# Reordering the copies out of a shared PSUM slot, and moving the low halves of the pair features from VectorE to GpSimd

**Profiler page.** One profiled execution on the slowest core, in us unless ns is written; L12 is line 12 of the kernel. 1 busy time (PEld: TensorE's weight loads), 2 busy tenths in 40 slices (PEclk: granted clock), 3 DMA queues, 4 the chain that ended last, 5 costly groups with the idle time before them and its releaser, 6 DMA issues. The chain is left out here.

```text
span 7520.7 us, 98927 instructions
## 1 busy us (share of the span) xinstructions
PE 5556.8 (74%) x25873; PEld 2344.8 (31%) x25873; DVE 5993.3 (80%) x6424; ACT 4372.4 (58%) x5647; POOL 4668.3 (62%) x2209
## 2 busy tenths in 40 slices
PE   1102028888888888888888888888888888886877
PEld 1101013333333333333333333333333333332555
DVE  4234139999999999989999999999899999996444
ACT  3224126667666676666666666676666666664111
POOL 1122137777777787777777777777777777774000
PEclk6555569999999999999999999999999999997666
DMA  6776755555555555555555555555555555554010
GB/s 147 176 190 164 207 160 152 157 160 165 164 158 158 157 161 160 158 156 163 160 162 164 166 163 164 158 166 161 160 160 160 159 158 162 163 160 132 20 29 22
DMA packets 303806, 1140.45 MB, mean 152 GB/s; under 512 B 36941, under 2 KB 67892, under 8 KB 288756
## 3 DMA queue, kind: packets, MB, share of 16 engines
q1 hardware_dynamic: 303220, 1133.75, 51.4%
HBM read 797.41 MB, written 343.39 MB: 152 GB/s over the span
## 5 line engine op out<-in xcount | busy, mean ns | idle before, releaser
L757 PE MATMUL f_slots<-f_wq,f_wk 108*128 108x384 f16 x13828 | 3108.9, 337 | 575.7 <-DVE f_prod L983 244.3
L983 DVE SCALAR_TENSOR_TENSOR f_prod<-f_slots,f_prod 128x768 f32<-128x768 f32 x2592 | 2458.9, 949 | 263.9 <-PE f_slots L757 230.4
L983 DVE SCALAR_TENSOR_TENSOR f_expo<-f_slots,f_expo 128x768 f32<-128x768 f32 x2592 | 2455.5, 947 | 138.7 <-PE f_slots L757 67.8
L1017 POOL TENSOR_TENSOR f_expo<-f_expo,f_last 128x768 f32<-128x768 f32 x865 | 1596.3, 1845 | 1237.4 <-ACT f_last L876 1237.4
L757 PEld LDWEIGHTS f_slots<-f_wq,f_wk 108*128 108x128 f16 x13828 | 1075.3, 99 | 2778.6 <-DVE f_expo L983 978.5
L1023 POOL TENSOR_TENSOR f_prod<-f_prod,f_expo 128x768 f32<-128x768 f32 x864 | 1826.1, 2114 | 28.3 <-issue 22.4
L876 ACT ACTIVATE f_last<-f_slots 128x768 f32<-128x768 f32 x865 | 699.4, 809 | 811.9 <-PE f_slots L757 811.8
L748 PE MATMUL f_slots<-f_ex 98*128 98x384 f16 x5190 | 1044.9, 339 | 113.1 <-ACT f_last L876 56.4
L869 ACT ACTIVATE f_prod<-f_slots 128x768 f32<-128x768 f32 x865 | 701.8, 811 | 693.5 <-PE f_slots L757 691.2
L883 ACT ACTIVATE f_pow<-f_prod,f_r 128x768 f32<-128x768 f32 x864 | 803.4, 930 | 137.9 <-POOL f_prod L1023 137.9
L774 PE MATMUL f_av_ps<-f_pow,f_vv 128*17 128x384 f32 x3456 | 745.9, 511 | 138.9 <-ACT f_pow L887 137.6
(11 more groups left out here) (131 smaller groups left out, 3125.5 us busy)
## 6 DMA issues: line engine op xcount, KB each, us to landing
f_wq<-s_feat SPq DMA_DIRECT2D x195, 648.0 KB
f_wk<-s_feat SPq DMA_DIRECT2D x195, 648.0 KB
s_feat<-f_part SPq DMA_DIRECT2D x396, 288.0 KB, 5.2
f_uu<-s_qtrig SPq DMA_DIRECT2D x301, 216.0 KB
f_vb<-s_qtrig SPq DMA_DIRECT2D x301, 216.0 KB
f_uu<-s_ktrig SPq DMA_DIRECT2D x297, 216.0 KB
f_vb<-s_ktrig SPq DMA_DIRECT2D x297, 216.0 KB
f_odd<-s_qpows SPq DMA_DIRECT2D x66, 576.0 KB
```

The source lines that it names most:

```text
L757: mm = nc.tensor.matmul(slots[:, slot, k, 0:QC], wk[:, par, pair, kt], wq[:, par, pair, q], start=True, stop=True)
L983: nc.vector.scalar_tensor_tensor(limb, slots[:, CHAIN_SLOTS[c % 2], :, 0:QC], GNORM, limb, ALU.mult, ALU.mult).then_inc(chained, 1)
L1017: nc.gpsimd.tensor_tensor(expo[:, w % RING], expo[:, w % RING], last[:], ALU.mult).then_inc(joined, 1)
```

**Starting point.**

| | before |
|---|---|
| median of 3 runs | 7538.61 us |
| profiled execution, its own time | 7522.49 us |
| its span | 7520.7 us |
| granted TensorE clock, mean | 0.875 |
| VectorE busy | 5993.3 us (80%) |
| TensorE matmul busy | 5556.8 us (74%) |
| GpSimd busy | 4668.3 us (62%) |
| ScalarE busy | 4372.4 us (58%) |
| the same v load, one pair of heads apart | issued at 3405.97 and 3587.73 us |

**Reference program.**

```python
diff = q[:, :, :, None, :] - k[:, :, None, :, :]
near0 = jnp.abs(diff) < 1e-08
safe = jnp.where(near0, jnp.float32(1.0), diff)
s = jnp.where(near0, R, jnp.sin(R * safe) / safe)
score = jnp.prod(s, axis=-1)
a4 = score ** 4
attn = a4 / (jnp.sum(a4, axis=-1, keepdims=True) + EPS)
out = jnp.einsum('bhqk,bhkd->bhqd', attn, v)
```

**Patch.** Three things. The shared slot takes exponent, last pair, first pair, in place of exponent, first pair, last pair; so the join needs only the first two, and the chain of VectorE starts with `expo`. The low half of a feature tile is made by GpSimd as a plain subtraction, in the step after the next tile's multiply; for that ScalarE first scales the product in place, in a unit of its own, and makes the high half one step later. The exponent jobs and the even powers stand in other steps. Of the diff:

```diff
 JOBS = {17: (2, 0, 0), 18: (2, 0, 1), 20: (2, 0, 2), 21: (2, 1, 0), 23: (2, 1, 1), 24: (2, 1, 2),
-        26: (3, 0, 0), 0: (1, 0, 1), 2: (1, 0, 2), 3: (1, 1, 0), 5: (1, 1, 1), 6: (1, 1, 2)}
+        0: (1, 0, 0), 1: (1, 0, 1), 2: (1, 0, 2), 3: (1, 1, 0), 4: (1, 1, 1), 5: (1, 1, 2)}
 JPH = 2 * NQ
-EVENS = {2: (1, 1), 15: (2, 0), 19: (2, 1), 24: (3, 0)}
-EARLY = JPH + 1
+EVENS = {2: (1, 1), 14: (2, 0), 20: (2, 1), 26: (3, 0)}
 ROUNDS = (2, 1)
...
         out_stored = [sem("f_out_stored0"), sem("f_out_stored1")]
-        multiplied, high, rest, evened = sem("f_multiplied"), sem("f_high"), sem("f_rest"), sem("f_evened")
+        multiplied, lifted, high, rest, evened = sem("f_multiplied"), sem("f_lifted"), sem("f_high"), sem("f_rest"), sem("f_evened")
         chain_filled, exponent_filled, first_filled, last_filled = (sem("f_chain_filled"), sem("f_exponent_filled"),
...
                                 exponent_part(0, side, i, k)
-                    for k in range(2):
-                        exponent_part(1, 0, 0, k)
                     def head_ready(h, m, par):
...
                                 head_ready(2 * j + 2, j + 1, 0)
-                            pe.wait_ge(last_copied, u + 1)
+                            pe.wait_ge(first_copied, u + 1)
                             exponent_fill(ahead)
...
                             pe.wait_ge(exped, u + 2)
-                            pair_fill(ahead, 0, AHEAD_SLOT).then_inc(first_filled, 1)
+                            pair_fill(ahead, PAIRS - 1, AHEAD_SLOT).then_inc(last_filled, 1)
                             chain_fill(j, w, 2)
...
                             chain_fill(j, w, 3)
-                            pe.wait_ge(first_copied, u + 2)
-                            pair_fill(ahead, PAIRS - 1, AHEAD_SLOT).then_inc(last_filled, 1)
+                            pe.wait_ge(last_copied, u + 2)
+                            pair_fill(ahead, 0, AHEAD_SLOT).then_inc(first_filled, 1)
                             chain_fill(j, w, 4)
...
                     pe.wait_ge(exped, 1)
+                    pair_fill(0, PAIRS - 1, AHEAD_SLOT).then_inc(last_filled, 1)
+                    pe.wait_ge(last_copied, 1)
                     pair_fill(0, 0, AHEAD_SLOT).then_inc(first_filled, 1)
-                    pe.wait_ge(first_copied, 1)
-                    pair_fill(0, PAIRS - 1, AHEAD_SLOT).then_inc(last_filled, 1)
                     step(0, True)
...
-                    def split_high(g, tile):
+                    def scale_up(g, tile):
...
                         act.wait_ge(multiplied, TILES * g + tile + 1)
+                        nc.scalar.activation(uu[:, slot, :], uu[:, slot, :], ACT.Copy, scale=GSCALE).then_inc(lifted, 1)
+
+                    def split_high(g, tile):
+
+                        slot = tile % SLOTS
                         if not (type(g) is int and g == 0 and tile < SLOTS):
                             act.wait_ge(feat_stored[slot], 16 * (slot_sum(STORES_OF, slot, TILES) * g + slot_sum(STORES_OF, slot, tile)))
-                        nc.scalar.activation(part[:, slot, 0, :], uu[:, slot, :], ACT.Copy, scale=GSCALE).then_inc(high, 1)
+                        act.wait_ge(lifted, TILES * g + tile + 1)
+                        nc.scalar.activation(part[:, slot, 0, :], uu[:, slot, :], ACT.Copy).then_inc(high, 1)
                     def exponent_ahead(u, w):
...
                     for tile in range(TILES):
+                        scale_up(0, tile)
                         split_high(0, tile)
-                    exponent_job(1, 1, 0, 0)
                     exponent_ahead(0, 0)
+                    last_ahead(0)
                     first_ahead(0, 0)
-                    last_ahead(0)
                     def step(j, first):
...
                                 read_sums(*((j, w - 2) if w > 1 else (j - 1, STEP + w - 2)))
+                            last_ahead(u + 1)
                             first_ahead(u + 1, w + 1)
-                            if w % EVERY == 1:
-                                split_high(j + 1, w // EVERY)
-                            last_ahead(u + 1)
                             if not (first and w == 0):
                                 square(u - 1, w - 1)
+                            if w % EVERY == 1:
+                                scale_up(j + 1, w // EVERY)
+                            if w % EVERY == 2:
+                                split_high(j + 1, w // EVERY)
                             if w in JOBS:
...
-                    def split_rest(g, tile):
-
-                        slot = tile % SLOTS
-                        dve.wait_ge(high, TILES * g + tile + 1)
-                        nc.vector.scalar_tensor_tensor(part[:, slot, 1, :], uu[:, slot, :], GSCALE, part[:, slot, 0, :],
-                                                       ALU.mult, ALU.subtract).then_inc(rest, 1)
-
                     for side in range(2):
...
                             exponent_job(0, 0, side, i)
-                    for tile in range(TILES):
-                        split_rest(0, tile)
-                    exponent_job(1, 1, 0, 0)
-
                     def step(j):
...
                                 if c == 0:
+                                    dve.wait_ge(joined, u + 1)
+                                elif c == 1:
                                     dve.wait_ge(first_copied, u + 1)
-                                elif c == 1:
-                                    dve.wait_ge(joined, u + 1)
                                 else:
...
                                 dve.wait_ge(chain_filled, MULS * u + c + 1)
-                                limb = (prod, expo)[c % 2][:, w % RING]
+                                limb = (expo, prod)[c % 2][:, w % RING]
                                 nc.vector.scalar_tensor_tensor(limb, slots[:, CHAIN_SLOTS[c % 2], :, 0:QC], GNORM,
...
                                     exponent_job(2 * j + ahead, ahead % 2, side, i)
-                                if c == 5 and w % EVERY == 1:
-                                    split_rest(j + 1, w // EVERY)
...
+                    def split_rest(g, tile):
+
+                        slot = tile % SLOTS
+                        pool.wait_ge(high, TILES * g + tile + 1)
+                        nc.gpsimd.tensor_tensor(part[:, slot, 1, :], uu[:, slot, :], part[:, slot, 0, :], ALU.subtract).then_inc(rest, 1)
+
                     def even(h, side):
...
                         multiply(0, tile)
+                        if tile > 0:
+                            split_rest(0, tile - 1)
+                    split_rest(0, TILES - 1)
                     even(1, 0)
...
                             join(STEP * j + w + 1, w + 1)
+                            if w == 1 and not first:
+                                split_rest(j, TILES - 1)
+                            elif w > 1 and w % EVERY == 1:
+                                split_rest(j + 1, w // EVERY - 1)
                             if w in EVENS:
...
                     complete(STEP * BH // 2 - 1, -1)
+                    split_rest(BH // 2, TILES - 1)
```

More of the change, by code:

```diff
@@ L847, in exponent_job @@
                                              bias=lift[:, side:side + 1]).then_inc(high_made, 1)
+                    def scale_up(g, tile):
+                        slot = tile % SLOTS
+                        act.wait_ge(multiplied, TILES * g + tile + 1)
+                        nc.scalar.activation(uu[:, slot, :], uu[:, slot, :], ACT.Copy, scale=GSCALE).then_inc(lifted, 1)
                     def split_high(g, tile):
                         slot = tile % SLOTS
-                        act.wait_ge(multiplied, TILES * g + tile + 1)
                         if not (type(g) is int and g == 0 and tile < SLOTS):
                             act.wait_ge(feat_stored[slot], 16 * (slot_sum(STORES_OF, slot, TILES) * g + slot_sum(STORES_OF, slot, tile)))
-                        nc.scalar.activation(part[:, slot, 0, :], uu[:, slot, :], ACT.Copy, scale=GSCALE).then_inc(high, 1)
+                        act.wait_ge(lifted, TILES * g + tile + 1)
+                        nc.scalar.activation(part[:, slot, 0, :], uu[:, slot, :], ACT.Copy).then_inc(high, 1)
                     def exponent_ahead(u, w):
```

**Effect.** Slower: a run takes 7.1% more time than it did.

The changed kernel took 8065.31 us (median of 4 runs, 8053.99 to 8095.52) against 7539.37 us before: 1.0706 times as long, 95% interval 1.0676 to 1.0736. It is 526 us slower.

The account below looks back on a forecast made before the run. VectorE bounded the attention step at 6.7 us; GpSimd's sum would make it 5.9. Of 22 us gained a pair, two 10 us stalls take most: about 180 us against 182, plus 15 us at the start; likeliest 7460 us, range 7180 to 7620.

Parts of the forecast that it names:

- both v loads would come late and stall TensorE by some 10 us each: SyncE queue, steps 8 and 26: v loads behind later low halves cause two stalls of about 10 us a pair.
- steps would shrink from 6.7 to 5.9 us and give 22 us a pair: Attention steps: without VectorE's low halves, GpSimd's sum near 5.9 us sets the step, saving 22 of 182 us a pair.
- old waits were few: TensorE's waits for v before the change, 17 times, were put at a few of the 22 us gained a pair.
- the first nine tiles would add 15 us: Kernel start: the first nine tiles' low halves, serial on GpSimd, add 15 us.
- stalls of 16 us each and 7700 us were the strongest way to lose: SyncE queue: head load still fills it at v's issue; pair 187 us, kernel near 7700; slower overall given 0.33.

**Why the prediction was wrong.**

It gave 7460 us, with a range up to 7620; the kernel took 8065.31. (Its own terms, 2 us less a pair for 32 pairs and 15 us more at the start, make 7490.)

**The main cause of the loss is that the low halves come three steps later, and the SyncE queue holds the loads for the next heads behind them.** Two runs show it from both sides. With the low halves made late in the kernel before, and nothing else changed, it took 8419.52 us (one run) against 7540.68. With the low halves made on time in the changed kernel, and queue and work left alone, it took 7517.39 us against 8065.31. In the traces the v loads of a pair were issued 36.6 and 144.8 us after its step 0 before, and 46.0 and 171.8 us after it in the changed kernel (means of 26 pairs); they land 14.8 us after issue, and TensorE waits. The two steps of a pair at whose ends TensorE takes up a head, steps 7 and 25, grew by 8.2 and 11.5 us, 618 us summed over the 32 pairs.

*That both v loads would come late and stall TensorE by some 10 us each.* Right, in cause and in size: 19.7 us a pair against 20. SyncE stood for 2793.9 us at stores for a low half (1405.4 before), with loads that needed none behind them. The Trainium skill, "DMA: Bandwidth & Descriptors", section "Anatomy of one DMA — SWDGE (gpsimd) path", says of the DMA engines, among its notes on transfers that GpSimd issues, that any wait on a semaphore happens on the issuing sequencer before dispatch; the trace agrees for SyncE's queue, by those 2793.9 us.

*That steps would shrink from 6.7 to 5.9 us and give 22 us a pair.* This is the step that failed. It took the busy times of the fullest engine as the step's length. The 25 steps outside the two stalls shrank from 6.62 to 6.53 us on average, 2.4 us a pair, 0.1 of what was put in. The step was not VectorE's sum alone: with the low halves on GpSimd and on time, VectorE was busy for 551 us less and idle ahead of its chain for 624 us more. Between 1300 and 6500 us of that run VectorE was busy for 4350 us and GpSimd for 4358, 5.6 us a step for each, so the sums were about right; a step took 6.7 us all the same.

By steps, in the changed kernel: the seven steps that lost a low half from VectorE and had no stall (1, 4, 10, 13, 16, 19, 22) became 11.8 us shorter together, and the other 18 became 9.4 us longer. Part of that is VectorE's exponent jobs (its part of making the exponent's features), which wait for ScalarE's part of the same job. The waits before, then after (who for whom, us, times, longest):

```profile
DVE f_ex L953 <- ACT f_ex L846: 17.0, 32, 0.6
```

```profile
DVE f_ex L958 <- ACT f_ex L843: 179.4, 223, 0.9
```

The waits after are 0.8 us each in steps 1, 2, 4, 5, 17, 20 and 23. In steps 1 and 4 the job stands behind the new scaling; in the other five it stands behind the high half, which the change put one step later, into steps that have a job. In these five it is 4.1 us a pair, where it was 0.5 before; how much of the 9.4 us would be gone without it is not shown. A piece of the changed kernel's timeline, in steps 8 and 9 of a pair, shows ScalarE's part in the shared slot:

```profile
3517.99 1.14 PE L747 MATMUL f_slots<-f_ex 98*128 98x384 f16 x6
...
3518.21 1.15 ACT L858 ACTIVATE f_part<-f_uu 128x1152 f16<-128x1152 f32 x1
...
3519.27 0.83 ACT L890 ACTIVATE f_pow<-f_pow 128x768 f32<-128x768 f32 x1
...
3520.00 0.80 ACT L865 ACTIVATE f_expo<-f_slots 128x768 f32<-128x768 f32 x1
...
3521.45 0.81 ACT L879 ACTIVATE f_last<-f_slots 128x768 f32<-128x768 f32 x1 [0.65 <-PE f_slots L756]
3521.77 0.96 DVE L977 SCALAR_TENSOR_TENSOR f_expo<-f_slots,f_expo 128x768 f32<-128x768 f32 x1 [0.45 <-PE f_slots L756]
```

The exponent is filled at 3519.13, but ScalarE reads it only at 3520.00, behind a high half and a square; the last pair's copy follows only at 3521.45, and VectorE's product waits 0.45 us for a fill that stands behind in TensorE's order. The extra scaling of 1.15 us lies in this chain: leaving it out (on the changed kernel with the loads of v and of the q powers moved forward) made four steps 0.5 to 0.9 us shorter, though steps that wait for loads took it back and only 0.4% was left. That the step's length comes from such links between the engines is read from these waits; how much each link holds when no load is late is not shown.

*That old waits were few.* Held: TensorE's matmuls waited 17 times for v before, 38.4 us in all, and 42 times after, 485.5 us.

*That the first nine tiles would add 15 us.* Missed, and small: the chain of step 0 of the first pair began at 1078.6 us after, 1082.4 before.

*That stalls of 16 us each and 7700 us were the strongest way to lose.* The loss needed no longer stalls; it needed the gain in the steps to be absent.

The two other parts of the change, by themselves: the new order of the slot made the old kernel 1.7% faster (7408.73 us), and putting the old order back on the changed kernel, with its v loads issued right behind the head loads, cost 135 us. All parts together, on time, took 7517.39 us. So low halves on GpSimd with the scaling on ScalarE, with their shifted jobs, do not pay even on time: against before the two kernels stand at 0.9966 and 0.9831, about 109 us apart.

**What to carry to other kernels.**

Ahead of moving a unit to a later step, follow everything that waits for it in program order on the queues: a load that doesn't need it can be late by it, and moving one such load forward can let the next one show: with the v loads alone moved forward the changed kernel took 7638.43 us, and with the load of the q powers moved forward as well 7718.31. An engine that is busy for 90% of a phase is not proof that the phase is its sum: look at whether its idle time grows when it gets less to do (here 624 us more idle for 551 us less busy). Part a bundled change and time each part; here one part alone was worth 1.7% and the bundle lost 7.1%.

**What the runs showed of the hardware.**

VectorE's low half reads two operands from SBUF, and it and GpSimd's products stretch each other. From the timeline of the kernel before:

```profile
3390.91 1.82 POOL L1017 TENSOR_TENSOR f_expo<-f_expo,f_last 128x768 f32<-128x768 f32 x1 [2.72 <-ACT f_last L876]
...
3391.67 2.28 DVE L961 SCALAR_TENSOR_TENSOR f_part<-f_uu,f_part 128x1152 f16<-128x1152 f32 x1
...
3392.68 3.75 POOL L1011 TENSOR_TENSOR f_evn<-f_evn,f_odd 128x1152 f32<-128x1152 f32 x1
```

VectorE's 2.28 us reach 1.2 us beyond the end of the join at 3392.73, and the even power that started under it took 3.75 us where 2.64 us is its mean in the changed kernel. The chain products, with one operand in PSUM, leave the join at 1.82 us. The Trainium skill, "SBUF — State Buffer", section "SBUF: two separate sides", calls the pair of ports that the two engines share an exclusive lock for a whole instruction, which a VectorE operation with two SBUF inputs takes against a GpSimd operation that reads SBUF; these three rows agree. With the low half gone from VectorE, GpSimd's complete took 1818 ns on average in the changed kernel, against 2114 ns before and 2156 ns with the new order alone.

The stalls also cost some of TensorE's clock. In the changed kernel's trace, around one stall, the granted clock was 1.00 from 3490 to 3500 us, 0.50 (1.2 of 2.4 GHz) from 3504 to 3514 us, where no matmul ran until 3509.57, and 0.82 from 3514 to 3520. The six matmuls of an exponent took 2.10 us at 3509.57 and 1.14 us one step earlier. Steps 8 and 26, right behind the stalls, took 6.81 and 7.72 us; in the changed kernel with the v loads moved forward, without these stalls, they took 6.15 and 7.21. From that difference the slower clock behind the stalls costs, as an estimate, at most 1.2 us a pair. Between 1300 and 6500 us the mean granted clock was 0.96 before, 0.93 in the changed kernel, and 0.96 again with the low halves on time.

A GpSimd subtraction with one float16 input and a float16 output took 2381 ns for 1152 elements a partition, less than the 2635 ns of its float32 multiply of the same size. A v load of 128 x 153 elements landed 12.4 us after its issue at the least, before and after the change; why it takes so long wasn't tested.
